# Layer 3's attention: the output matrix as two float32r parts side by side, and weight tiles of half the size

## Chip, cores and metric

One core of one Trainium2 chip (trn2). The metric is the device time of one execution of the whole program, in microseconds (us).

## The reference

The program is a network of four layers over x (16 batches of 128 tokens, 256 wide), each an attention and a feed-forward part. The change lies in layer 3's attention alone:

```python
ln_out = _ln(hidden_states, ln_w, ln_b)
q = _fp8_linear_pertensor(ln_out, wq, ...)       # 16 heads of 128; k and v likewise, 8 heads each
core = _gqa(_ln(q), _ln(k), v)                   # own attention
qx = _fp8_linear_pertensor(ln_out, wqx, ...)
xout = _gqa(_ln(qx), _ln(kx), vx)                # cross attention, kx and vx from cond @ w_kv_x
cat = jnp.concatenate([core, xout], axis=-1)     # 2 x 2048 wide
catq = _div_clamp_fp8(cat, proj_smooth)          # divide, clip, bfloat16, round to fp8 values
return jnp.einsum('bsi,oi->bso', catq, wproj) * (proj_in_scale * proj_w_scale)
```

It is added to x. catq holds values that bfloat16 holds exactly; wproj is float32, and so has to be cut into parts that the matrix engine's faster types hold.

## The kernel before

The stage `stage_l3_attention` computes row statistics and then runs `Layer3Pass` twice: the own pass (tiles named a3o_...) and the cross pass (a3x_...). Each pass takes the 16 batches one after the other. In a step of the software pipeline four batches are under way at different stages: "a" (attention and output of batch b), "c" (values, centring and turning of the heads of b+1), "p" (projection and statistics of b+2), "r" (rows, rounding of b+3). Two steps form the body of a loop that runs six times; the first and last steps are written out. The order of the tasks in a step is a list written out by hand, OWN_ORDER and CROSS_ORDER. Each engine walks the same list and takes the tasks it has a part in, so the list fixes each engine's queue; semaphores join the queues.

What an engine does per batch:
- TensorE: `project` (six products of 512 columns, 4 or 6 float32r matmuls each, L2846), `project_values` (two), `turn_heads` (L2887), per unit u of 4: `scores` (L2899), `turn_probs` (L2907), `apply` (L2914) and `output` (L2927). `output` multiplies catq (bfloat16, as the stationary operand) with wparts, PARTS = 3 bfloat16 parts of wproj: 4 heads × 3 parts = 12 matmuls of 256 columns per unit, 48 per batch, all summed in o_ps[:, 0:256].
- VectorE: `statistics` (L3090), `deviation` (L3096 to L3107), `maximum` (L3119), `normalise` (L3123, L3126), `round_task` per unit (L2530, L2532, L2534 in the helper, L3135, and L3139, which writes catq), `magic_task` and `quantise` in the own pass (L3073 to L3079), `center_here`, and `add` (L3143), which scales o_ps and adds it to X.
- ScalarE: `exponential` (L2968), `keep` (L2977), `keep_values` (L2983), `affine_task` (L2993), `turned` (L3000), `scale` (L3007).
- GpSimd (POOL): `inverse` (L2810, a power) and 20 `center` instructions (L2819).

`round_task` and `magic_task` use the helper `round_fp8_magic16`: clip, take the exponent bits, make a magic constant, with a drain between dependent instructions. It writes exponent and magic into scratch tiles of their own.

The projections' weights are cut by `Layer3Matrices` into a high and a low float32r part. A tile is 1024 columns of one chunk, TILES = 8 per pass. SP loads tile t into the raw buffer t % 2 when the low part of tile t - 2 is made (`sp_load`, L2568), ScalarE makes the high part (`act_high`, L2574, L2576), VectorE the low part (`dve_low`, L2582, L2585). For the own pass this stands between the first two steps (`cut_weights`); tiles 0 and 1 are loaded before the row statistics. The cross pass's tiles are cut in the own pass's last two batches, one tile in each of the four `next_weights` calls of a batch. On SP's queue the own tiles come first, then wproj, then the cross tiles.

wproj is loaded over the tile qk and cut in `cut_output`, after the second step: ScalarE casts a half to bfloat16, VectorE subtracts, for two parts in two halves, the last subtraction writing the third part; four casts (L3022) and four subtractions (L3156). ScalarE's first `affine` and TensorE's first `output` wait for all four.

Of the kernel before, what the change touches and what calls it, by code (L numbers as in the profile page):

```python
# [2525 lines left out]
def round_fp8_magic16(nc, v16, exponent, magic):  # L2526


    v = nc.vector
    v.tensor_scalar(v16, v16, -FP8_MAX, FP8_MAX, ALU.max, ALU.min)  # L2530
    v.drain()
    v.tensor_scalar(exponent.bitcast(I16), v16.bitcast(I16), EXPONENT_BITS >> 16, None, ALU.bitwise_and)  # L2532
    v.drain()
    return v.tensor_scalar(magic, exponent, 2.0 ** -6, 1.5 * 2.0 ** 4, ALU.max, ALU.mult)  # L2534


class Layer3Matrices:
# [3 lines left out]
    TILES = 8  # L2541

    def __init__(self, nc, st):
# [3 lines left out]
        self.wraw = st.sb("wraw", [P, 2, 1024])  # L2547
# [7 lines left out]
    def tile(self, t):  # L2555


        own, c, k = t < self.TILES, t % 2, t % self.TILES // 2
        w, n = (self.wq, 1024 * k) if k < 2 else (self.wkv, 1024 * (k - 2))
        name = f"a3_{'own' if own else 'cross'}_{'wq' if k < 2 else 'wkv'}"  # L2560
        variant = max(k - 1, 0) if own else (3 if k < 2 else None)
        scale = None if variant is None else self.in_scale[:, variant, c:c + 1]
        return name, c, n, w[:, 0, c, n:n + 1024], w[:, 1, c, n:n + 1024], scale

    def sp_load(self, sp, dram, t):
        name, c, n, high, low, scale = self.tile(t)
        wait(sp, self.low_ready, t - 1)
        sp.dma_start(self.wraw[:, t % 2, :], dram[name][:, c, n:n + 1024]).then_inc(self.wraw_in[t % 2], 16)  # L2568
# [23 lines left out]
class Layer3Pass:  # L2592
# [15 lines left out]
        ("a", "turn", 0), ("c", "center here", 2), ("p", "keep", 1), ("p", "project", 1), ("c", "center", 1),  # L2608
        ("r", "turn", 1), ("a", "turned", 0), ("a", "normalise", 1), ("p", "project", 2), ("a", "next weights", 0),
# [3 lines left out]
        ("a", "normalise", 2), ("p", "keep", 3), ("a", "scores", 3), ("a", "next weights", 1), ("a", "turn", 2),  # L2613
# [3 lines left out]
        ("a", "round", 1), ("c", "affine", 1), ("a", "next weights", 2), ("a", "apply", 2), ("p", "statistics", 3),  # L2617
# [32 lines left out]
    def run(self):  # L2650
# [7 lines left out]
        with Stage(nc, self.name) as st:  # L2658
# [87 lines left out]
            def half(t, h):  # L2746
                return t[:, 8 * h:8 * h + 8, :].rearrange("p k n -> p (k n)")
# [588 lines left out]
```

## Time and profile before

| | us |
|---|---|
| median of 3 runs | 2940.05 |
| lowest, highest | 2937.6, 2942.43 |
| the profiled execution | 2937.88 |
| its span in the trace | 2936.1 |
| own pass of layer 3, first power of GpSimd to last add | 1517.4 to 2002.9 |
| cross pass, likewise | 2024.0 to 2469.5 |

| engine | busy us in the span | share |
|---|---|---|
| TensorE matmul (PE) | 2291.1 | 78% |
| TensorE weight load (PEld), beside it | 1674.8 | 57% |
| VectorE (DVE) | 1847.2 | 63% |
| ScalarE (ACT) | 1493.4 | 51% |
| GpSimd (POOL) | 1495.4 | 51% |

The span runs from the program's first to its last instruction in the trace; times of rows count from its start. Busy time is that of instructions on an engine's data path: drains, semaphores and branches are not in it, so an engine can be held up without being busy. The mean granted clock of TensorE is 0.897 of full speed.

### The profile page before, as it was taken

The page shows a single profiled execution, that of the slowest core. Times are in us where ns is not written, and L with a number is a line of the kernel's source. Part 1 is how long each engine was busy: PE and PEld are TensorE (multiplying, and loading weights), DVE is VectorE, ACT ScalarE, POOL GpSimd, SP SyncE. Part 2 cuts the span into 40 slices and gives each one's busy share as a digit, 9 for nine tenths or more (in the row PEclk, how much of TensorE's full clock was granted, in tenths as well). Part 3 has the DMA queues.
Part 4 walks back from the last instruction along what each step waited for, and adds up shares of the span by engine and source line. Part 5 has one row for each costly group of instructions (what it writes and reads, how often), then busy time and mean ns, then how long its engine had stood idle before and what let it go on. Part 6 is the DMA issues. An engine that isn't in the chain of part 4 may idle for free. (4 is left out here: it accounts for less than half of the span.)

```text
span 2936.1 us, 46383 instructions
## 1 busy us (share of the span) xinstructions
PE 2291.1 (78%) x14566; PEld 1674.8 (57%) x14574; DVE 1847.2 (63%) x3739; ACT 1493.4 (51%) x3353; POOL 1495.4 (51%) x1487
## 2 busy tenths in 40 slices
PE   4788233685897667679739999976999996999997
PEld 2333012344654433268527777764888884788885
DVE  3777378564545535345557888865888875666565
ACT  0667252573120026534348888864888874344443
POOL 5442000631000144158337888863888883788882
PEclk9999665796999769979869999997999997899999
DMA  5232100443021223323220000001000000334343
GB/s 126 66 86 69 52 0 7 141 146 124 34 113 65 52 58 87 76 79 97 67 87 1 0 0 0 0 30 54 6 5 5 4 1 18 89 113 114 101 113 92
DMA packets 119750, 174.63 MB, mean 59 GB/s; under 512 B 25389, under 2 KB 79693, under 8 KB 116383
## 3 DMA queue, kind: packets, MB, share of 16 engines
q1 hardware_dynamic: 119583, 172.53, 20.7%
q8 instruction: 90, 1.47, 0.2%
q14 instruction: 77, 0.63, 0.1%
HBM read 122.49 MB, written 11.48 MB: 46 GB/s over the span
## 5 line engine op out<-in xcount | busy, mean ns | idle before, releaser
L478 DVE TENSOR_REDUCE a_mraw<-a_first_ps 128x4 f32<-128x1024 f32 (+1 forms) x256 | 310.4, 1221 | 148.6 <-PE a_first_ps L329 148.2
L386 ACT ACTIVATE a_et<-a_second_ps 128x1024 f32<-128x1024 f32 x256 | 262.1, 1024 | 160.4 <-PE a_second_ps L347 158.3
L2819 POOL TENSOR_SCALAR a3o_raw<-a3o_raw,a3o_mu,a3o_dev 128x128 f32<-128x128 f32 x320 | 304.6, 964 | 4.8 <-issue 4.8
L2819 POOL TENSOR_SCALAR a3x_raw<-a3x_raw,a3x_mu,a3x_dev 128x128 f32<-128x128 f32 x320 | 283.6, 899 | 4.8 <-issue 4.8
L1669 DVE TENSOR_TENSOR f3e_hidden_low<-f3e_hidden,f3e_hidden_high 128x512 fp32r<-128x512 f32 x96 | 115.9, 1207 | 126.3 <-ACT f3e_hidden_high L1627 125.9
L1538 POOL TENSOR_TENSOR f3e_product<-f3e_silu,f3e_up 128x512 f32<-128x512 f32 x96 | 143.4, 1496 | 73.2 <-PE f3e_u_ps L1554 46.0
L364 PE MATMUL a_o_ps<-a_et,a_vt 128*32 128x256 f32 x2048 | 167.5, 399 | 7.4 <-ACT a_osb L416 6.2
L347 PE MATMUL a_second_ps<-a_qs,a_ks 64*128 64x256 bf16 (+2 forms) x896 | 117.6, 298 | 65.2 <-ACT a_et L386 55.7
L329 PE MATMUL a_first_ps<-a_ks,a_qs 64*128 64x256 bf16 (+2 forms) x1280 | 123.1, 267 | 19.1 <-DMA a_ks<-a_parts 10.3
L347 PEld LDWEIGHTS a_second_ps<-a_qs,a_ks 64*128 64x128 bf16 (+1 forms) x896 | 42.0, 96 | 165.1 <-ACT a_et L386 129.5
L1620 ACT ACTIVATE f3e_silu<-f3e_g_ps 128x512 f32<-128x512 f32 x96 | 57.4, 598 | 144.3 <-PE f3e_g_ps L1554 137.3
L1663 DVE TENSOR_TENSOR f3e_hidden<-f3e_product,f3e_spread 128x512 f32<-128x512 f32 x96 | 125.0, 1303 | 7.0 <-DMA f3e_spread<-f3e_shares 7.0
L2810 POOL TENSOR_TENSOR a3o_dev<-a3o_var,a3o_minus_half 128x24 f32<-128x24 f32 x16 | 68.6, 4285 | 116.4 <-DVE a3o_var L3107 116.4
L145 POOL MEMSET a2s_half<- 128x16 f32 x1 | 0.1, 112 | 220.3 <-POOLq L43 220.3
L2968 ACT ACTIVATE a3x_weights<-a3x_s_ps,a3x_nmax 128x128 f32<-128x128 f32 x256 | 91.1, 378 | 33.3 <-DVE a3x_nmax L3119 33.0
L2810 POOL TENSOR_TENSOR a3x_dev<-a3x_var,a3x_minus_half 128x24 f32<-128x24 f32 x16 | 68.9, 4304 | 70.5 <-DVE a3x_var L3107 70.5
L2846 PE MATMUL a3x_p_ps<-a_wkv,a3x_ctx_parts 128*128 128x512 f32 x384 | 103.6, 413 | 0.0
L2968 ACT ACTIVATE a3o_weights<-a3o_s_ps,a3o_nmax 128x128 f32<-128x128 f32 x256 | 93.0, 411 | 19.2 <-DVE a3o_nmax L3119 19.0
L2846 PE MATMUL a3o_p_ps<-a_wq,a3o_xq 128*128 128x512 f32 x256 | 79.1, 442 | 26.7 <-ACT a3o_vv L2983 17.5
L2927 PE MATMUL a3x_o_ps<-a3x_wparts,a3x_catq 128*128 128x256 bf16 x768 | 96.1, 276 | 2.0 <-DVE a3x_catq L3139 2.0
L329 PEld LDWEIGHTS a_first_ps<-a_ks,a_qs 64*128 64x128 bf16 (+1 forms) x1280 | 71.8, 100 | 45.3 <-issue 16.5
L2927 PE MATMUL a3o_o_ps<-a3o_wparts,a3o_catq 128*128 128x256 bf16 x768 | 94.9, 274 | 1.9 <-DVE a3o_catq L3139 0.7
(547 smaller groups left out, 6829.9 us busy)
## 6 DMA issues: line engine op xcount, KB each, us to landing
f_w<-in_f_w SPq DMA_DIRECT2D x16, 1216.0 KB, 8.6
a_qs<-a_parts SPq DMA_DIRECT2D x144, 128.0 KB, 2.4
f_raw<-in_f_w SPq DMA_DIRECT2D x60, 256.0 KB, 3.3
a_ks<-a_parts SPq DMA_DIRECT2D x96, 128.0 KB, 2.4
f3e_spread<-f3e_shares SPq DMA_DIRECT2D x64, 192.0 KB, 3.0
f2e_spread<-f2e_shares SPq DMA_DIRECT2D x36, 256.0 KB, 3.4
f3e_spread<-f3e_shares SPq DMA_DIRECT2D x64, 128.0 KB, 3.0
f_raw<-in_f_w SPq DMA_DIRECT2D x60, 128.0 KB, 3.3
```

The source lines that it names most:

```text
L329: last = nc.tensor.matmul(self.first_ps[:, g % 2, u, c * N:c * N + N], self.queries(p, self.ROWS, b, tq, rows), self.keys(p, self.ROWS, b, ...
L347: last = nc.tensor.matmul(out, self.keys(p, self.ROWS_WITH_MAXIMA, b, t, rows), self.queries(p, self.ROWS_WITH_MAXIMA, b, tq, slice(0, N)) ...
L364: last = nc.tensor.matmul(self.o_ps[32 * j:32 * j + 32, columns], self.vt[:, b // 2 % self.NV, b % 2, c, self.block(k, j), :], self.et[:, ...
L386: self.nc.scalar.activation(self.et[:, g % self.WAVES_HELD, :, :], self.second_ps[:, :, :], ACT.Exp, scale=self.scale).then_inc(self.e_rea ...
L478: v.tensor_reduce(out, self.first_ps[:, g % 2, :, :].rearrange("p u (c n) -> p u c n", n=N), AX.X, ALU.max).then_inc(self.max_taken, 1)
L1538: nc.gpsimd.tensor_tensor(product[:, n % self.PRODUCTS, :], silu[:, n % 2, :], up[:, n % 2, :], ALU.mult).then_inc(product_ready, 1)
L1663: nc.vector.tensor_tensor(hidden[:, n % 3, :], product[:, n % self.PRODUCTS, :], spread[:, n % self.SPREAD, :], ALU.mult).then_inc(hidden_ ...
L2810: nc.gpsimd.tensor_tensor(dev[:, :], var[:, :], minus_half[:, :], ALU.pow)
L2819: mm = nc.gpsimd.tensor_scalar(head, head, mu[:, h:h + 1], dev[:, h:h + 1], ALU.subtract, ALU.mult)
L2846: mm = nc.tensor.matmul(out, lhs, rhs, start=(i == 0), stop=(i == len(pairs) - 1))
L2927: mm = nc.tensor.matmul(o_ps[:, 0:D], catq[:, u % 2, h, :], wparts[:, p, 4 * u + h, :], start=(u == 0 and h == 0 and p == 0), stop=(u == U ...
L2968: mm = nc.scalar.activation(weights[:, u % 2, h, :], s_ps[:, h, :], ACT.Exp, bias=nmax[:, u % 2, h:h + 1], accum_out=total[:, u % 2, h:h + 1])
```

## The change

- The output matrix becomes two float32r parts, side by side in the tile wparts [128, 16, 2, 256]. catq is float32r. `output` makes one matmul of 512 columns per head, 4 per unit and 16 per batch, into all 512 columns of o_ps; `add` adds both halves to X, one after the other with a drain between them. `cut_output` has two casts and two subtractions.
- Weight tiles have 512 columns, TILES = 16; `next_weights` takes two tiles per call. TensorE's `project` waits for the tiles of each unit by itself (`2 * r + 2` for every r).
- `round_fp8_magic16` makes the exponent in place in magic, and `round_task` uses part of the same magic tile as `magic_task`.
- Both ORDER lists are new. In the own pass, by engine: TensorE's row turn 1 goes ahead of turn probs 0; VectorE's round 2 ahead of statistics 3; ScalarE and GpSimd as before. In the cross pass TensorE's project, apply, scores and output tasks change places; ScalarE takes exponential 1 ahead of turned 0, and keeps earlier; VectorE takes statistics 2 ahead of maximum 3, statistics 4 and 5 ahead of rounds 2 and 3. The starts on VectorE (maximum 0, normalise 0, maximum 1) stay.

```diff
-def round_fp8_magic16(nc, v16, exponent, magic):
+def round_fp8_magic16(nc, v16, magic):
...
-    v.tensor_scalar(exponent.bitcast(I16), v16.bitcast(I16), EXPONENT_BITS >> 16, None, ALU.bitwise_and)
+    v.tensor_scalar(magic.bitcast(I16), v16.bitcast(I16), EXPONENT_BITS >> 16, None, ALU.bitwise_and)
     v.drain()
-    return v.tensor_scalar(magic, exponent, 2.0 ** -6, 1.5 * 2.0 ** 4, ALU.max, ALU.mult)
+    return v.tensor_scalar(magic, magic, 2.0 ** -6, 1.5 * 2.0 ** 4, ALU.max, ALU.mult)
...
-    TILES = 8
+    TILES = 16
+    N = 512
...
-        self.wraw = st.sb("wraw", [P, 2, 1024])
+        self.wraw = st.sb("wraw", [P, 2, self.N])
...
-            catq = sb("catq", [P, 2, 4, P], BF16)
-            wparts = sb("wparts", [P, PARTS, 16, D], BF16)
+            magic = sb("magic", [P, 4, 2, P], BF16)
+            cmagic = magic[:, 0:2, :, :].rearrange("p k c n -> p (k c) n")
+            catq = sb("catq", [P, 2, 4, P], F32R)
+            wparts = sb("wparts", [P, 16, 2, D], F32R)
...
-                        if isinstance(b, int) and b == 0 and r % 2 == 0:
-                            mats.ready(pe, own, r + 2)
+                        if isinstance(b, int) and b == 0:
+                            mats.ready(pe, own, 2 * r + 2)
...
                         for h in range(4):
-                            for p in range(PARTS):
-                                mm = nc.tensor.matmul(o_ps[:, 0:D], catq[:, u % 2, h, :], wparts[:, p, 4 * u + h, :],
-                                                      start=(u == 0 and h == 0 and p == 0),
-                                                      stop=(u == U - 1 and h == 3 and p == PARTS - 1))
+                            mm = nc.tensor.matmul(o_ps[:, :], catq[:, u % 2, h, :],
+                                                  wparts[:, 4 * u + h, :, :].rearrange("p k n -> p (k n)"),
+                                                  start=(u == 0 and h == 0), stop=(u == U - 1 and h == 3))
...
-                        for p in range(2):
-                            for h in range(2):
-                                if p:
-                                    act.wait_ge(part_left, h + 1)
-                                nc.scalar.copy(half(wparts[:, p, :, :], h), half(wproj, h)).then_inc(part_taken, 1)
+                        for h in range(2):
+                            nc.scalar.copy(wparts[:, 8 * h:8 * h + 8, 0, :], wproj[:, 8 * h:8 * h + 8, :]
+                                           ).then_inc(part_taken, 1)
...
-                            t = mats.TILES + 4 * (b - B + 2) + j
+                            t = mats.TILES + 8 * (b - B + 2) + 2 * j
...
                             mats.act_high(act, t)
+                            mats.act_high(act, t + 1)
...
+                        v.scalar_tensor_tensor(cols(self.X, b), o_ps[:, D:2 * D], out_scale[:, 0:1], cols(self.X, b),
+                                               ALU.mult, ALU.add)
+                        v.drain()
                         v.scalar_tensor_tensor(cols(self.X, b), o_ps[:, 0:D], out_scale[:, 0:1], cols(self.X, b),
                                                ALU.mult, ALU.add).then_inc(added, 1)
...
-                        for p in range(2):
-                            for h in range(2):
-                                dve.wait_ge(part_taken, 2 * p + h + 1)
-                                out = half(wproj if p == 0 else wparts[:, 2, :, :], h)
-                                v.tensor_tensor(out, half(wproj, h), half(wparts[:, p, :, :], h),
-                                                ALU.subtract).then_inc(part_left, 1)
+                        for h in range(2):
+                            dve.wait_ge(part_taken, h + 1)
+                            v.tensor_tensor(wparts[:, 8 * h:8 * h + 8, 1, :], wproj[:, 8 * h:8 * h + 8, :],
+                                            wparts[:, 8 * h:8 * h + 8, 0, :].bitcast(F32),
+                                            ALU.subtract).then_inc(part_left, 1)
...
-                            mats.dve_low(dve, mats.TILES + 4 * (b - B + 2) + j)
+                            t = mats.TILES + 8 * (b - B + 2) + 2 * j
+                            mats.dve_low(dve, t)
+                            mats.dve_low(dve, t + 1)
```

## Rows read from the trace of the kernel before

**Rows 1.** Three stretches: length; busy PE, PEld, DVE, ACT, POOL (x instructions); PEclk, DMA share, GB/s
```profile
1461.00:1503.04 42.04, 2.70 (x6) 1.45 (x6) 15.17 (x29) 12.32 (x17) 3.02 (x2) 0.50 0.35 115
1576.00:1942.40 366.40, 345.56 (x2209) 275.89 (x2208) 305.63 (x982) 303.61 (x959) 306.08 (x286) 1.00 0.00 0
2078.10:2416.80 338.70, 338.66 (x2288) 295.90 (x2288) 273.12 (x909) 277.27 (x882) 288.23 (x286) 1.00 0.02 4
```

**Rows 2.** In order of time, own pass: VectorE, last ScalarE; start, length, [idle before]
```profile
1745.87 0.48 DVE L3143 SCALAR_TENSOR_TENSOR X<-a3o_o_ps,a3o_out_scale,X 128x256 f32 x1
...
1748.53 0.18 DVE L3123 RECIPROCAL a3o_inv_total<-a3o_total 128x4 f32<-128x4 f32 x1 [1.25 <-ACT a3o_weights L2968]
...
1773.67 0.48 DVE L3143 SCALAR_TENSOR_TENSOR X<-a3o_o_ps,a3o_out_scale,X 128x256 f32 x1
...
1777.38 0.18 DVE L3123 RECIPROCAL a3o_inv_total<-a3o_total 128x4 f32<-128x4 f32 x1 [2.20 <-ACT a3o_weights L2968]
...
1802.52 0.48 DVE L3143 SCALAR_TENSOR_TENSOR X<-a3o_o_ps,a3o_out_scale,X 128x256 f32 x1
...
1773.97 1.28 ACT L2983 ACT_TABLE_LOAD   x1 [2.42 <-PE a3o_p_ps L2846]
```

**Rows 3.** In order of time, cross pass, VectorE, one batch
```profile
2211.14 0.18 DVE L3123 RECIPROCAL a3x_inv_total<-a3x_total 128x4 f32<-128x4 f32 x1 [1.57 <-ACT a3x_weights L2968]
...
2212.51 0.69 DVE L3119 TENSOR_REDUCE a3x_nmax<-a3x_s_ps 128x4 f32<-128x512 f32 x1 [0.42 <-PE a3x_s_ps L2899]
...
2214.97 0.18 DVE L3123 RECIPROCAL a3x_inv_total<-a3x_total 128x4 f32<-128x4 f32 x1 [0.36 <-ACT a3x_weights L2968]
...
2222.24 0.39 DVE L2530 TENSOR_SCALAR a3x_cat<-a3x_cat 128x512 bf16<-128x512 bf16 x1 [0.60 <-ACT a3x_cat L3007]
```

**Rows 4.** In order of time, cross pass, TensorE
```profile
2174.11 1.47 PE L2927 MATMUL a3x_o_ps<-a3x_wparts,a3x_catq 128*128 128x256 bf16 x12
2175.42 1.10 PE L2914 MATMUL a3x_av_ps<-a3x_probst,a3x_vv 128*128 128x256 f32 x4
...
2186.62 1.16 PE L2846 MATMUL a3x_p_ps<-a_wq,a3x_xq 128*128 128x512 f32 x4
2187.62 1.05 PE L2914 MATMUL a3x_av_ps<-a3x_probst,a3x_vv 128*128 128x256 f32 x4
```

**Rows 5.** Instructions of three lines: count, ns min/median/max, first and last start
```profile
L3139 DVE TENSOR_TENSOR a3o_catq<-a3o_cat,a3o_cmagic x64: 424/429/518, 1565.6 to 2000.4; 128x512 bf16<-128x512 bf16 x64
...
L3079 DVE TENSOR_TENSOR a3o_xq<-a3o_value,a3o_magic x16: 943/951/952, 1478.1 to 1901.0; 128x768 fp32r<-128x768 bf16 x16
...
L3126 DVE TENSOR_TENSOR a3o_weights<-a3o_weights,a3o_inv_total x64: 691/696/909, 1551.1 to 1990.9; 128x512 f32<-128x512 f32 x64
```

**Rows 6.** In order of time, own pass's start, VectorE's weight cuts
```profile
1478.94 2.47 DVE L2585 SCALAR_TENSOR_TENSOR a_wq<-a_wraw,a_in_scale,a_wq 128x1024 fp32r<-128x1024 f32 x2
...
1501.76 1.28 DVE L2585 SCALAR_TENSOR_TENSOR a_wkv<-a_wraw,a_in_scale,a_wkv 128x1024 fp32r<-128x1024 f32 x1 [2.10 <-ACT a_wkv L2576]
```

**Rows 7.** DMA issues by tile: count, size, median us to landing
```profile
a_qs<-a_parts SPq DMA_DIRECT2D x144, 128.0 KB, 2.4
f_raw<-in_f_w SPq DMA_DIRECT2D x60, 256.0 KB, 3.3
...
a_wraw<-in_a_own_wkv SPq DMA_DIRECT2D x4, 512.0 KB, 4.2
```

**Rows 8.** Float32r casts and subtractions of 512, another stage: ns min/median/max
```profile
L1627 ACT CAST f3e_hidden_high<-f3e_hidden x96: 619/622/624, 2549.6 to 2914.3; 128x512 fp32r<-128x512 f32 x96
...
L1669 DVE TENSOR_TENSOR f3e_hidden_low<-f3e_hidden,f3e_hidden_high x96: 677/1227/1426, 2550.3 to 2914.9; 128x512 fp32r<-128x512 f32 x96
```

**Rows 9.** The output matrix's cut on VectorE, own pass: ns min/median/max
```profile
L3156 DVE TENSOR_TENSOR a3o_qk<-a3o_qk,a3o_wparts x2: 2284/2304/2325, 1516.9 to 1519.1; 128x2048 f32<-128x2048 f32 x2
```

**Rows 10.** In order of time, own pass's last batch: VectorE, ScalarE
```profile
1995.38 1.22 DVE L2582 TENSOR_TENSOR a_wkv<-a_wraw,a_wkv 128x1024 fp32r<-128x1024 f32 x1
...
1996.00 1.06 ACT L2574 CAST a_wkv<-a_wraw 128x1024 fp32r<-128x1024 f32 x1
```

More of the change, by code:

```diff
@@ L2555, in tile @@
     def tile(self, t):
+        N = self.N
         own, c, k = t < self.TILES, t % 2, t % self.TILES // 2
-        w, n = (self.wq, 1024 * k) if k < 2 else (self.wkv, 1024 * (k - 2))
-        name = f"a3_{'own' if own else 'cross'}_{'wq' if k < 2 else 'wkv'}"
-        variant = max(k - 1, 0) if own else (3 if k < 2 else None)
+        w, n = (self.wq, N * k) if k < 4 else (self.wkv, N * (k - 4))
+        name = f"a3_{'own' if own else 'cross'}_{'wq' if k < 4 else 'wkv'}"
+        variant = max(k // 2 - 1, 0) if own else (3 if k < 4 else None)
         scale = None if variant is None else self.in_scale[:, variant, c:c + 1]
-        return name, c, n, w[:, 0, c, n:n + 1024], w[:, 1, c, n:n + 1024], scale
+        return name, c, n, w[:, 0, c, n:n + N], w[:, 1, c, n:n + N], scale
     def sp_load(self, sp, dram, t):
@@ L2567, in sp_load @@
         wait(sp, self.low_ready, t - 1)
-        sp.dma_start(self.wraw[:, t % 2, :], dram[name][:, c, n:n + 1024]).then_inc(self.wraw_in[t % 2], 16)
+        sp.dma_start(self.wraw[:, t % 2, :], dram[name][:, c, n:n + self.N]).then_inc(self.wraw_in[t % 2], 16)
     def act_high(self, act, t):
@@ L2607 @@
         ("a", "maximum", 1), ("r", "value", 0), ("a", "scores", 1), ("p", "statistics", 0), ("a", "exponential", 1),
-        ("a", "turn", 0), ("c", "center here", 2), ("p", "keep", 1), ("p", "project", 1), ("c", "center", 1),
-        ("r", "turn", 1), ("a", "turned", 0), ("a", "normalise", 1), ("p", "project", 2), ("a", "next weights", 0),
[3 rows of a table removed]
-        ("a", "normalise", 2), ("p", "keep", 3), ("a", "scores", 3), ("a", "next weights", 1), ("a", "turn", 2),
[3 rows of a table removed]
-        ("a", "round", 1), ("c", "affine", 1), ("a", "next weights", 2), ("a", "apply", 2), ("p", "statistics", 3),
[3 rows of a table removed]
-        ("p", "statistics", 5), ("a", "next weights", 3), ("a", "scale", 3), ("p", "inverse", 0), ("a", "output", 2),
-        ("p", "deviation", 0), ("c", "affine", 4), ("c", "turn", 5), ("a", "add", 0), ("c", "affine", 5),
-        ("a", "output", 3),
+        ("r", "turn", 1), ("c", "center here", 2), ("p", "keep", 1), ("a", "turn", 0), ("c", "center", 1),
+        ("p", "project", 1), ("a", "turned", 0), ("a", "normalise", 1), ("p", "project", 2),
+        ("a", "next weights", 0), ("p", "keep", 2), ("p", "statistics", 1), ("a", "scores", 2), ("r", "value", 1),
+        ("a", "maximum", 2), ("a", "turn", 1), ("a", "exponential", 2), ("c", "turn", 0), ("p", "statistics", 2),
+        ("a", "turned", 1), ("c", "center", 3), ("a", "apply", 0), ("r", "magic", 0), ("a", "scale", 0),
+        ("p", "project", 3), ("a", "normalise", 2), ("p", "keep", 3), ("a", "scores", 3), ("a", "next weights", 1),
[3 rows of a table added]
+        ("a", "turn", 3), ("a", "round", 1), ("c", "affine", 1), ("a", "next weights", 2), ("a", "apply", 2),
[3 rows of a table added]
+        ("c", "turn", 4), ("p", "statistics", 5), ("a", "next weights", 3), ("a", "scale", 3), ("p", "inverse", 0),
+        ("a", "output", 2), ("p", "deviation", 0), ("c", "affine", 4), ("c", "turn", 5), ("a", "add", 0),
+        ("c", "affine", 5), ("a", "output", 3),
     ]
@@ L2627 @@
         ("c", "keep values", 0), ("a", "normalise", 0), ("c", "project values", 1), ("c", "center", 0),
-        ("c", "keep values", 1), ("a", "maximum", 1), ("a", "scores", 1), ("r", "value", 0), ("a", "turn", 0),
-        ("r", "quantise", 0), ("a", "turned", 0), ("p", "project", 0), ("a", "exponential", 1),
-        ("c", "center here", 2), ("a", "apply", 0), ("p", "keep", 0), ("a", "normalise", 1), ("p", "project", 1),
[13 rows of a table removed]
+        ("c", "keep values", 1), ("a", "maximum", 1), ("a", "scores", 1), ("r", "value", 0), ("p", "project", 0),
+        ("r", "quantise", 0), ("a", "exponential", 1), ("a", "turn", 0), ("a", "turned", 0), ("c", "center here", 2),
[14 rows of a table added]
     ]
@@ L2672, in run @@
                 value16 = sb("value16", [P, 4, 2, P], BF16)
-                exponent = sb("exponent", [P, 4, 2, P], BF16)
-                magic = sb("magic", [P, 4, 2, P], BF16)
             else:
@@ L2744, in run @@
             U, L, M = self.UNITS, self.LN_UNITS, 2
-            def half(t, h):
-                return t[:, 8 * h:8 * h + 8, :].rearrange("p k n -> p (k n)")
             def steps(engine, tasks, cut_weights=None, cut_output=None):
@@ L2987, in affine_task @@
                         if isinstance(b, int) and b == 0 and m == 0:
-                            act.wait_ge(part_left, 4)
+                            act.wait_ge(part_left, 2)
                         act.wait_ge(heads_turned, at_batch(b, L, m + 1))
@@ L3067, in magic_task @@
                         round_fp8_magic16(nc, *(t[:, :, :, :].rearrange("p k c n -> p (k c n)")
-                                                for t in (value16, exponent, magic)))
+                                                for t in (value16, magic)))
                     def quantise(b, k):
@@ L3131, in round_task @@
                         dve.wait_ge(scaled, at_batch(b, U, u + 1))
-                        c16, e16, m = (flat(t) for t in (cat16[:, u % 2, :, :], cexponent[:, :, :], cmagic[:, :, :]))
-                        round_fp8_magic16(nc, c16, e16, m)
+                        c16, m = flat(cat16[:, u % 2, :, :]), flat(cmagic)
+                        round_fp8_magic16(nc, c16, m)
                         v.drain()
```

4 lines of the change are left out of this document (1 added, 3 removed), and 42 rows, old and new, of tables (CROSS_ORDER, OWN_ORDER).

## The prediction

> **What bounds the kernel now.** I went from the stages inward. First the busy time of each engine in stretches [rows 1]: the change touches only layer 3's attention, which runs as an own pass and a cross pass over 16 batches. In the own pass's steady stretch no engine is full: of 366.4 us TensorE has 345.6 busy, GpSimd 306.1, VectorE 305.6, ScalarE 303.6. In the cross pass's, TensorE has 338.66 of 338.70. So the cross pass is bound by TensorE, and a cheaper product looks like a gain there. Busy time leaves out the drains between VectorE's dependent instructions, so I next read VectorE in order of time over single batches. One batch ends where X is written. In the own pass batches take 27.80 and 28.85 us in turn, a loop body holding two [rows 2]. In the first VectorE stands idle for 1.25 us, waiting for ScalarE's exponentials of unit 0, whose maximum it has just made, and otherwise for two waits of under 0.3 us. In the second the wait is 2.20 us, as ScalarE loads its table in between (1.28 us). Everything else is work and drains. The own pass is bound by VectorE's chain, and its wait has nothing else to fill it.
>
> In the cross pass the same reading finds four waits in 26.05 us: 1.57 for the exponentials of unit 0, 0.42 for TensorE's scores of unit 1, which need those exponentials, 0.36 and 0.60 for later ones [rows 3]. So VectorE is occupied for about 23.0 us of 26.05. The first two waits, 2.0 us, are a round trip VectorE to ScalarE (to TensorE) and back; the new order leaves that start as it is (maximum 0, normalise 0, maximum 1). The other two could be filled.
>
> **TensorE's part.** 12 products of 256 bf16 columns take 1.31 us from their start to that of the next group, four 512-column float32r products 1.00 us [rows 4]. Per batch 4 × 1.31 = 5.24 us become 4 × 1.00 = 4.0: 1.25 us less. In the cross pass TensorE's work would fall from 26.05 to 24.8.
>
> **VectorE's part.** catq is written as float32r, not bf16. The bf16 subtraction takes 0.43 us; bf16 in and float32r out takes 0.95 for 768 elements, and a plain float32 product of 512 takes 0.69 [rows 5]. The last two lie on one line, 0.26 us for 256 elements, so I take 0.69 for catq too: 0.26 more, four times a batch, 1.0 us. The add becomes two passes of 0.48 with a drain between them [rows 2]: at least 0.40, at most 0.65, taken as 0.55. The magic constants in place and the shared scratch keep shapes and types: nothing, and no wait, as all of it is VectorE's, in order. Sum: 1.55 us more per batch. GpSimd's centring loses up to 1.0 us of shared time, but it is idle 4 to 5 us per batch now, 60.3 us in 13 batches and 50.5 in the cross pass's 13 [rows 1]: hidden.
>
> **Steady steps.** Own pass, plain batch: VectorE's chain has no slack, 27.80 + 1.55 = 29.35. Batch with the table load: there exponential 0 waits for TensorE's value product and the load, not for the maximum, so the add's 0.55 hides, and the output products before it are 0.31 shorter: 28.85 + 1.0 − 0.3 = 29.55. Mean +1.13, bounds 0.7 and 1.6; The steady stretch holds 13 periods (286 GpSimd instructions, 22 a batch) and one more comes before it, 14: +16. Moving the row turn, and round 2 ahead of statistics 3, changes none of the waits named.
> Cross pass: TensorE would allow 24.8, VectorE needs 23.0 + 1.55 + 2.0 = 26.55. VectorE becomes the bound and the period grows by 0.5 in spite of the cheaper products, if the order fills both other waits perfectly; 14 periods, +7 (−4 to +14).
>
> **Own pass's start.** Eight weight tiles become sixteen of half the size, still with two raw buffers. Before, VectorE cuts the first two from 1478.94, 2.47 us long, and the last from 1501.76 to 1503.04 [rows 6]: the six tiles that are not there yet take three rounds of the two buffers, 7.2 us each (load 4.2, two cuts, and a queue behind the other buffer). Now fourteen are not there: seven rounds. A 512 KB tile lands 4.2 us after its issue, a 256 KB load elsewhere 3.3, a 128 KB one 2.4 [rows 7]; I take 3.1, between the last two and nearest to its own size. ScalarE's cast of 512 takes 0.62, VectorE's subtraction 0.68 undisturbed [rows 8]. A round is 3.1 + 0.62 + 0.68 + 0.06 = 4.46, seven are 31.2, from about 1480.2: the cut ends near 1511.4, +8.5 (bounds: landing after 2.4 and 4.2 us, +3.5 and +16). The finer readiness waits of TensorE give nothing, as ScalarE's keep of the first projection and VectorE's rows stand behind the whole cut in their queues. The output matrix's cut halves: two casts and two subtractions of 2.3 us instead of four each [rows 9], some 4.4 us less on VectorE; but the step it lies in is held by GpSimd, whose 20 centrings follow a variance made before that cut. I take 1 us for it in each pass. The matrix's load, queued on SP behind the last tile, starts some 10 us later and has some 13 us until it is needed: hidden.
>
> **Own pass's end.** The cross pass's weights are cut in the last two batches, now two tiles per call, so each call empties both buffers. Calls 2 and 3 lie close: in the last batch VectorE's low part of call 2 starts at 1995.38 and ScalarE's call 3 at 1996.00 [rows 10]; the batch before is alike. Before, call 3's buffer had long been filled. Now its loads are issued only after call 2's low parts (about 1.4 us from their start) and land 3.1 us later: ScalarE stands some 3 to 4 us in call 3, and scale 3, round 3 and output 3 are queued behind it. +3.5 and +4.0, bounds 4 and 10 together: +7.5.
>
> **Sum.** 7.5 + 16 + 7.5 for the own pass, −1 + 7 + 0.5 (last round and add) for the cross pass: +37.5 on the profiled execution's 2937.9 (span 2936.1), 2975.4. The median of the runs lies 2.2 above it: **2977**.
>
> **The rivals.** A difference under about 0.2% (6 us) can't be told from none here.
> (a) The weight cuts are hidden: loads land early enough, or the start is held by something else. For it: the DMA engines' share is 0.35 there [rows 1]. Against it: ScalarE and VectorE wait for exactly these loads. +22.5: 2962.
> (b) The cross pass stays with TensorE: its VectorE waits all shrink, because they only echo TensorE's fullness. Then 24.8 per batch, −17.5 in place of +7: +13, 2953. Against it: the 1.57 us wait starts right after VectorE's own maximum.
> (c) The other side: VectorE's added 1.55 us hides in both passes and TensorE's queue sets both. Its place is VectorE's idle time in each batch; it decides from the point where 1.5 us of it can be filled. −17.5 twice, +14 at the edges: −21, 2919. For it: the busy times [rows 1]; against it: the 1.25 us wait of the own pass, after rows has already been put in it.
> (d) The longer subtraction is held up by GpSimd. A float32r subtraction of the same size takes 0.68 at best and 1.23 in the median in another stage, beside GpSimd's float32 work [rows 8]. Against it: beside the centring a two-source instruction of 512 has a median of 0.696 and a minimum of 0.691 [rows 5]. If it came to 1.23, 0.8 × 4 = 3.2 us per batch, about 3060. The Trainium skill, "SBUF — State Buffer", section "SBUF: two separate sides", calls the pair of ports that VectorE's two-source instructions share with GpSimd an exclusive lock, the loser of which "fully blocks"; by that rule this rival would be the forecast, and the own and cross rows here speak against VectorE being the loser.
>
> **How the numbers follow.** Forecast 0.60, (a) 0.12, (b) 0.12, (c) 0.10, (d) 0.06. The range, 2950 to 2997, holds the forecast with most of its bounds, (a) and (b). Faster: (c) and a little of (b), 0.11; same: the low ends of (b), 0.04; slower: the rest, 0.85.
>
> **What would show it.** Right: catq near 0.69 us; output groups of four starting 1.0 us apart from the next; own batches near 29.4, cross ones near 26.5 with TensorE no longer full; the last low part of the own weights near 1511; ScalarE waiting 3 us or more for a load in call 3. Wrong: cross batches under 26.0, own ones under 28.5, or a start no later than before.

## The result, and the profile after

The kernel after takes 2979.84 us in the median of 4 runs (2976.11 to 2981.99), the one before 2938.82 (2937.13 to 2942.43): ratio 1.0137, 95% interval [1.0119, 1.0154]. (The ratios here are the recorded ones of the two kernels' runs; they lie up to 0.0012 away from the quotients of the medians.) The forecast was 2977 and slower. The profiled execution took 2981.99 us, its span is 2980.2, 44.1 more than before.

Where that went, from the starts of GpSimd's inverses, VectorE's adds and the statistics that open the stage, in us:

| stretch | before | after | difference | forecast |
|---|---|---|---|---|
| all stages ahead of layer 3's attention | 1455.4 | 1458.7 | +3.3 | 0 |
| statistics to the own pass's first inverse | 62.0 | 70.6 | +8.6 | +8.5 |
| own pass, first inverse to second | 27.0 | 25.1 | −1.9 | −1 |
| own pass, 14 periods | 398.2 | 415.0 | +16.8 | +16 |
| last inverse to last add, own pass | 59.9 | 68.4 | +8.6 | +7.5 |
| to the cross pass's second inverse | 47.6 | 46.3 | −1.3 | −1 |
| cross pass, 14 periods | 367.0 | 377.5 | +10.5 | +7 |
| last inverse to last add, cross pass | 52.0 | 51.4 | −0.6 | +0.5 |
| the rest | 467.1 | 467.2 | +0.1 | 0 |

The first line is not of the change: over all fourteen kernels profiled here, which are the same up to that point, it lies between 1454.8 and 1460.1. Without it the span grew by 40.8, which agrees with the medians' 41.0.

The busy time in the two steady stretches of the kernel after (columns as in [rows 1]):

```profile
1587.10:1969.40 382.30, 333.74 (x1793) 254.22 (x1793) 325.79 (x995) 303.63 (x960) 313.75 (x287) 1.00 0.00 0
2112.70:2461.60 348.90, 337.88 (x1870) 271.33 (x1870) 293.97 (x923) 272.30 (x882) 287.07 (x287) 1.00 0.01 4
```

TensorE has 337.9 of 348.9 us in the cross pass, where it had all but 0.04 of 338.7 [rows 1]. It has become free and the pass longer. In the own pass it lost some 12 us of work and the pass grew all the same. VectorE's busy time per own batch went from 23.5 to 25.1.

Own pass in order of time, VectorE:

```profile
1734.50 0.48 DVE L3138 SCALAR_TENSOR_TENSOR X<-a3o_o_ps,a3o_out_scale,X 128x256 f32 x1
...
1737.85 0.18 DVE L3118 RECIPROCAL a3o_inv_total<-a3o_total 128x4 f32<-128x4 f32 x1 [1.28 <-ACT a3o_weights L2964]
...
1764.13 0.48 DVE L3138 SCALAR_TENSOR_TENSOR X<-a3o_o_ps,a3o_out_scale,X 128x256 f32 x1
1764.70 0.48 DVE L3141 SCALAR_TENSOR_TENSOR X<-a3o_o_ps,a3o_out_scale,X 128x256 f32 x1
...
1767.35 0.18 DVE L3118 RECIPROCAL a3o_inv_total<-a3o_total 128x4 f32<-128x4 f32 x1 [1.25 <-ACT a3o_weights L2964]
...
1793.53 0.48 DVE L3138 SCALAR_TENSOR_TENSOR X<-a3o_o_ps,a3o_out_scale,X 128x256 f32 x1
```

Add to add, 29.63 and 29.40 us, where it was 27.80 and 28.85 [rows 2]. The wait for unit 0's exponentials is 1.25 us at 1767.35 as before: VectorE's wait kept its size and its work grew. In the batch with the table load (that from 1734.50) the wait fell from 2.20 to 1.28, since the maximum now comes so late that the load lies almost wholly ahead of it. The two adds start 0.57 us apart, at 1764.13 and 1764.70.

Cross pass, VectorE, all its waits of over 0.14 us in one batch:

```profile
2277.32 0.18 DVE L3118 RECIPROCAL a3x_inv_total<-a3x_total 128x4 f32<-128x4 f32 x1 [1.57 <-ACT a3x_weights L2964]
...
2278.53 0.69 DVE L3114 TENSOR_REDUCE a3x_nmax<-a3x_s_ps 128x4 f32<-128x512 f32 x1 [0.27 <-PE a3x_s_ps L2896]
...
2299.28 0.21 DVE L3091 TENSOR_TENSOR a3x_mu<-a3x_stats 128x24 f32<-128x24 f32 x1 [0.16 <-issue]
```

The waits of 1.57 us and the one behind it are there, 0.36 and 0.60 [rows 3] are gone: the new list filled them, and 26.8 us a batch is VectorE's work plus a round trip. TensorE's group of four products takes 1.01 us from start to start in the rows below, and 1.03 in the median of the cross pass, where twelve took 1.31 [rows 4]:

```profile
2268.31 1.17 PE L2923 MATMUL a3x_o_ps<-a3x_wparts,a3x_catq 128*128 128x512 f32 x4
2269.32 0.60 PE L2884 MATMUL a3x_t_ps<-a3x_ident,a3x_raw 128*128 128x128 f32 x4
```

The subtraction that writes catq takes 0.696 us in the median against 0.429 [rows 5], in both passes and beside GpSimd (count, ns min/median/max):

```profile
L3134 DVE TENSOR_TENSOR a3o_catq<-a3o_cat,a3o_magic x64: 691/696/701, 1575.6 to 2034.4; 128x512 fp32r<-128x512 bf16 x64
L3134 DVE TENSOR_TENSOR a3x_catq<-a3x_cat,a3x_magic x64: 691/696/786, 2097.5 to 2510.5; 128x512 fp32r<-128x512 bf16 x64
```

GpSimd pays as well. Three centrings, the first with VectorE idle, the second with the bfloat16 subtraction inside it (kernel before), the third with the float32r one inside it (from 2237.03 to 2237.73):

```profile
2080.16 0.78 POOL L2816 TENSOR_SCALAR a3x_raw<-a3x_raw,a3x_mu,a3x_dev 128x128 f32<-128x128 f32 x1
2097.54 1.03 POOL L2819 TENSOR_SCALAR a3x_raw<-a3x_raw,a3x_mu,a3x_dev 128x128 f32<-128x128 f32 x1
2237.02 1.30 POOL L2816 TENSOR_SCALAR a3x_raw<-a3x_raw,a3x_mu,a3x_dev 128x128 f32<-128x128 f32 x1
```

Lengths on GpSimd are rough in this profile, but the three sizes are the usual ones of their kind in the cross pass. In the own pass GpSimd's busy time per batch went from 23.5 to 24.1 us, which its idle time holds.

The cut of the own pass's weights on VectorE, and the landing of a tile of 256 KB:

```profile
1482.38 1.41 DVE L2587 SCALAR_TENSOR_TENSOR a_wq<-a_wraw,a_in_scale,a_wq 128x512 fp32r<-128x512 f32 x2
...
1511.77 0.75 DVE L2587 SCALAR_TENSOR_TENSOR a_wkv<-a_wraw,a_in_scale,a_wkv 128x512 fp32r<-128x512 f32 x1 [1.88 <-ACT a_wkv L2578]
1514.18 0.75 DVE L2587 SCALAR_TENSOR_TENSOR a_wkv<-a_wraw,a_in_scale,a_wkv 128x512 fp32r<-128x512 f32 x1 [1.66 <-ACT a_wkv L2578]
```

```profile
a_wraw<-in_a_own_wkv SPq DMA_DIRECT2D x8, 256.0 KB, 2.7
```

The last low part ends at 1514.93, 56.2 us after the statistics, where it ended 47.6 after them [rows 6]. A buffer's round, from one load's issue to the next one's, is 4.2 us: 2.7 landing, 0.72 on ScalarE, 0.75 on VectorE. The second buffer falls behind, and its last tile waits 1.66 us for ScalarE, which waits for its load. At the end of the own pass, ScalarE in call 3 of the last two batches:

```profile
1996.43 1.33 ACT L2578 ACTIVATE a_wq<-a_wraw,a_in_scale 128x512 fp32r<-128x512 f32 x2 [3.17 <-DMA a_wraw<-in_a_cross_wq]
...
2030.21 0.62 ACT L2576 CAST a_wkv<-a_wraw 128x512 fp32r<-128x512 f32 x1 [3.18 <-DMA a_wraw<-in_a_cross_wkv]
```

These are 3.17 and 3.18 us for loads that were not issued until call 2 had emptied the buffers. The granted clock of TensorE is lower there too. The own pass's last step, the kernel before first, then the kernel after:

```profile
1972.40:2002.40 30.00, 19.61 (x112) 15.71 (x110) 17.89 (x37) 16.13 (x56) 0.00 (x0) 0.83 0.17 53
2003.10:2037.30 34.20, 20.83 (x80) 15.91 (x79) 19.75 (x43) 16.61 (x60) 0.00 (x0) 0.70 0.19 61
```

### The profile page after: what moved, and what is told of

It reads as the page before. It is cut to its first block and busy times, and to the rows that moved or that the text cites. A ratio compares the mean times of both kernels' runs of the same rounds, so it can differ in the third digit from the quotient of the medians.

```text
span 2980.2 us, 44437 instructions
## 1 busy us (share of the span) xinstructions
PE 2281.7 (77%) x13542; PEld 1624.7 (55%) x13550; DVE 1892.5 (64%) x3783; ACT 1484.1 (50%) x3365; POOL 1498.9 (50%) x1487
## 5 line engine op out<-in xcount | busy, mean ns | idle before, releaser
L386 ACT ACTIVATE a_et<-a_second_ps 128x1024 f32<-128x1024 f32 x256 | 262.1, 1024 | 165.2 <-PE a_second_ps L347 163.1
L2816 POOL TENSOR_SCALAR a3o_raw<-a3o_raw,a3o_mu,a3o_dev 128x128 f32<-128x128 f32 x320 | 312.2, 988 | 4.8 <-issue 4.8
L1620 ACT ACTIVATE f3e_silu<-f3e_g_ps 128x512 f32<-128x512 f32 x96 | 57.4, 598 | 144.1 <-PE f3e_g_ps L1554 137.1
L2964 ACT ACTIVATE a3o_weights<-a3o_s_ps,a3o_nmax 128x128 f32<-128x128 f32 x256 | 93.0, 409 | 27.8 <-DVE a3o_nmax L3114 27.5
L2923 PE MATMUL a3o_o_ps<-a3o_wparts,a3o_catq 128*128 128x512 f32 x256 | 79.7, 433 | 28.1 <-DVE a3o_catq L3134 28.1
L2896 PE MATMUL a3o_s_ps<-a3o_qk 128*128 128x128 f32 x512 | 75.6, 293 | 22.1 <-ACT a3o_weights L2964 21.0
```

Source lines behind the costliest of these rows:

```text
L386: self.nc.scalar.activation(self.et[:, g % self.WAVES_HELD, :, :], self.second_ps[:, :, :], ACT.Exp, scale=self.scale).then_inc(self.e_rea ...
L2816: mm = nc.gpsimd.tensor_scalar(head, head, mu[:, h:h + 1], dev[:, h:h + 1], ALU.subtract, ALU.mult)
L2964: mm = nc.scalar.activation(weights[:, u % 2, h, :], s_ps[:, h, :], ACT.Exp, bias=nmax[:, u % 2, h:h + 1], accum_out=total[:, u % 2, h:h + 1])
```

## The experiments

The theory: VectorE's chain of work, drains and the round trip to ScalarE sets the steady period in both passes, and every weight tile pays its load's latency. The rivals are that the period follows TensorE or the lists, and that the edges are hidden or held otherwise. Each kernel's periods, means of five own batches without and six with the table load (plain, load) and of ten cross batches, and the start (statistics to first inverse) and end of the own pass. The periods move by up to 0.03 us with the instruction from which one counts:

| kernel | median us, ratio [95% interval] | plain | load | cross | start | end |
|---|---|---|---|---|---|---|
| before | | 27.78 | 28.86 | 26.08 | 62.0 | 59.9 |
| after | 2979.8, 1.0137 [1.0119, 1.0154] | 29.38 | 29.66 | 26.79 | 70.6 | 68.4 |
| e1 bfloat16 catq and parts | 2949.8, 1.0027 [1.0016, 1.0038] | 28.40 | 28.60 | 26.04 | 70.6 | 66.9 |
| e2 one add | 2971.4, 1.0108 [1.0089, 1.0127] | 28.90 | 29.6 | 26.44 | 71.1 | 68.1 |
| e3 e1 with four buffers | 2931.8, 0.9965 [0.9954, 0.9976] | 28.38 | 28.64 | 26.00 | 57.4 | 59.4 |
| e4 before, tiles of 512 | 2952.5, 1.0049 [1.0030, 1.0067] | 27.83 | 28.90 | 26.05 | 71.1 | 65.3 |
| e5 before, two adds | 2948.8, 1.0033 [1.0020, 1.0045] | 28.30 | 28.82 | 26.38 | 62.5 | 62.2 |
| e6 after, old lists | 2984.6, 1.0160 [1.0143, 1.0177] | 29.43 | 29.64 | 27.03 | 70.7 | 69.3 |
| e7 before, new lists | 2948.5, 1.0027 [1.0015, 1.0040] | 27.83 | 28.86 | 26.58 | 63.9 | 60.7 |
| e8 before, exponential first | 2966.9, 1.0096 [1.0079, 1.0113] | 30.33 | 30.32 | 26.09 | 62.3 | 58.9 |
| e9 cheap products alone, old lists | 2943.9, 1.0012 [1.0002, 1.0021] | 27.80 | 28.50 | 25.93 | 70.8 | 64.8 |
| e10 the same, new lists | 2934.9, 0.9982 [0.9972, 0.9992] | 27.83 | 28.50 | 25.70 | 70.4 | 63.9 |
| e11 before, four buffers of 512 | 2932.0, 0.9968 [0.9956, 0.9980] | 27.82 | 28.84 | 26.04 | 56.8 | 60.2 |
| e12 before, six buffers of 512 | 2928.9, 0.9955 [0.9941, 0.9968] | 27.80 | 28.86 | 26.04 | 52.9 | 60.2 |

(Of e2's load batches one of 30.9 us is left out; just ahead of it, from 1672.6 to 1675.8, TensorE's granted clock was 0.50.)

**e1, the float32r write taken back.** Edit to the kernel after:

```diff
-            catq = sb("catq", [P, 2, 4, P], F32R)
-            wparts = sb("wparts", [P, 16, 2, D], F32R)
+            catq = sb("catq", [P, 2, 4, P], BF16)
+            wparts = sb("wparts", [P, 16, 2, D], BF16)
```

> The kernel after, with catq and the two parts of the output matrix in bfloat16 (the third part, which bfloat16 would need, is left out). TensorE has the same 16 products of 512 columns; VectorE's subtraction that writes catq falls back to 0.43 us. Theory (VectorE's chain sets the steady period in both passes): 4 x 0.26 = 1.0 us less per batch, own 29.4 and 29.6 to about 28.4 and 28.6, cross 26.8 to 25.8; some 28 batches, -28 us, 2952. Rival (the queues' new order or TensorE's waits set the period): periods stay within 0.2 us, 2980.

(The subtraction of `cut_output` drops its bitcast with it.) Own batches fell by 0.98 and 1.06, the cross batches by 0.75, the whole by 30 us. In the cross pass a quarter of the 1.04 (four times 0.26) is absorbed. TensorE has the same columns, but not the same time: its groups of bfloat16 follow each other after 0.87 us in place of 1.01, as in these rows of e9, which has the same products.

```profile
2236.50 1.03 PE L2923 MATMUL a3x_o_ps<-a3x_wparts,a3x_catq 128*128 128x512 bf16 x4
2237.37 1.04 PE L2884 MATMUL a3x_t_ps<-a3x_ident,a3x_raw 128*128 128x128 f32 x8
```

So e1 relieves both engines, and alone it does not say which of them counted. e9 below takes more off TensorE and nothing off VectorE; its plain own batches are those of the kernel before. In these the gain of e1 is VectorE's.

**e2, the second add taken away.**

```diff
-                        v.scalar_tensor_tensor(cols(self.X, b), o_ps[:, D:2 * D], out_scale[:, 0:1], cols(self.X, b),
-                                               ALU.mult, ALU.add)
-                        v.drain()
```

> The kernel after, with one add instead of two (the product with the second part is not added to X). Theory: cross batches 0.55 us shorter (26.8 to 26.25); own batches without the table load 0.55 shorter (29.4 to 28.85), those with it unchanged (29.6), as there the exponential waits for the table load and not for the maximum; 14 x 0.55 + 7 x 0.55 = -11.6 us, 2968. Rival (the add hides): 2980.

Plain own batches fell by 0.48, load batches were unchanged, as expected. The cross batches fell by 0.35, not 0.55; e1 against e10, the same edit with bfloat16 parts, gives 0.34.

**e3, four buffers.** To e1:

```diff
-        self.wraw = st.sb("wraw", [P, 2, self.N])
+        self.wraw = st.sb("wraw", [P, 4, self.N])
...
-        wait(sp, self.low_ready, t - 1)
+        wait(sp, self.low_ready, t - 3)
```

with the buffer and its semaphore chosen by t % 4, and four tiles loaded ahead of the row statistics.

> Kernel e1 with four raw buffers of 512 columns instead of two (they need the room that bfloat16 parts leave; the third part is left out as in e1). Theory (each weight tile pays its load's latency, as two small buffers hold too little in flight): the own pass's last low part ends 8 to 13 us earlier than in e1, the waits of over 3 us in call 3 of the last two batches vanish: -16 to -20 us against e1. Rival (the small tiles' own cost, or something else, holds start and end): within 5 us of e1.

The start is 13.2 us shorter, the end 7.5, the periods between them differ by 0.04 at most; the medians are 18 us apart. The edges are the loads' latency with two small buffers.

**e4, the small tiles alone.** Into the kernel before go the class of tiles, the readiness waits and the two tiles per call of the kernel after.

> The kernel before, with the weight tiles of 512 columns alone (16 tiles, two buffers, two tiles per call). Theory: own pass's start +8.6, its last two batches +8, nothing between them (27.8 and 28.9, cross 26.05): 2939 + 16 = 2955. Rival (the small tiles cost only together with the longer VectorE chain): 2939 to 2944.

The start is 9.1 us longer, about as expected (8.6); the end 5.5, not 8; the steady periods are unchanged. The other 3.1 us of the kernel after's end come with VectorE's longer chain, and its parts do not add up: without the float32r write 66.9 (e1), without the second add 68.1 (e2), without both 63.9 (e10).

**e5, two adds in the kernel before.**

```diff
+                        v.scalar_tensor_tensor(cols(self.X, b), o_ps[:, 0:D], 0.0, cols(self.X, b),
+                                               ALU.mult, ALU.add)
+                        v.drain()
```

> The kernel before, with a second add ahead of the first, of the same size and with the same drain (it adds o_ps times zero, so X stays as it is). Theory: own batches without the table load 27.8 to 28.35, those with it 28.85 as before; cross batches stay at 26.05 to 26.1, as there TensorE sets the period and VectorE's needed 25.0 become only 25.55; 7 x 0.55 = +4 us, 2943. Rival (VectorE's chain sets the cross period already in the kernel before): cross batches 26.6, +12 us, 2951.

The own pass did as told: 28.30 and 28.82. The cross pass did not: 26.38, 0.3 more, with TensorE's work untouched. So the kernel before had no 1 us of slack on VectorE in the cross pass. That spoke for the rival, and it was the first sign of what was wrong in the prediction's account of that pass.

**e6, e7, the lists.** The kernel after with the old lists, and the kernel before with the new ones; no other edit.

> The kernel after, with the two ORDER lists of the kernel before. Theory: own batches as in the kernel after (29.4 and 29.6), since the lists change none of VectorE's waits there; cross batches longer than 26.8, as the waits of 0.36 and 0.60 us that the new list fills come back in part: 27.1 to 27.8, +4 to +14 us, 2984 to 2994. Rival (the new lists are themselves to blame for the longer batches): cross at 26.1 to 26.5, 2970 or less.

> The kernel before, with the two new ORDER lists alone. Theory: own 27.8 and 28.9, cross 26.05 to 26.2 (TensorE is full under either list): 2936 to 2942. Rival (the new lists cost time by themselves): own or cross batches longer by over 0.3 us, 2945 or more.

e6: own batches as after, cross batches 0.24 longer (27.03, just short of the 27.1 expected at least), the medians 4.7 us apart. The new list is worth a little, and it is not to blame. e7 missed: the own pass is as before, but the cross batches are 0.50 longer. VectorE's waits over some eleven of them (us in total, times, longest):

```profile
DVE a3x_inv_total L3123 <- ACT a3x_weights L2968: 18.6, 17, 1.6
DVE a3x_nmax L3119 <- PE a3x_s_ps L2899: 8.3, 22, 0.5
DVE X L3143 <- PE a3x_o_ps L2927: 7.3, 11, 0.7
```

A wait of X on TensorE's last output products is new, 0.7 us in each batch: with twelve products per unit the new cross list brings TensorE to them too late. It pays with the shorter ones (e10 against e9, e6 against after).

**e8, exponential first.**

```diff
-        ("a", "scores", 0), ("c", "keep values", 0), ("a", "maximum", 0), ("c", "project values", 0),
-        ("a", "exponential", 0), ("r", "rows", 0), ...
+        ("a", "scores", 0), ("a", "maximum", 0), ("c", "project values", 0),
+        ("a", "exponential", 0), ("c", "keep values", 0), ("r", "rows", 0), ...
```

> The kernel before, with the own pass's list changed in one place: exponential 0 ahead of keep values 0, as the cross pass's list has it. Theory: ScalarE's table load leaves the loop body, as in the cross pass, or at least no longer stands ahead of exponential 0; each second own batch falls from 28.85 to 27.8: -6 us, 2933. Rival (those batches wait for TensorE's value product): no change, 2939.

Both wrong: own batches became 30.3 us. One of them in order of time, TensorE, ScalarE, VectorE:

```profile
1759.84 1.83 PE L2846 MATMUL a3o_p_ps<-a_wq,a3o_xq 128*128 128x512 f32 x4 [2.28 <-ACT a3o_vv L2983]
...
1757.61 0.37 ACT L2968 ACTIVATE a3o_weights<-a3o_s_ps,a3o_nmax 128x128 f32<-128x128 f32 x1 [3.50 <-DVE a3o_nmax L3119]
...
1763.63 0.69 DVE L3119 TENSOR_REDUCE a3o_nmax<-a3o_s_ps 128x4 f32<-128x512 f32 x1 [3.54 <-PE a3o_s_ps L2899]
```

ScalarE now stands 3.50 us for the maximum, with keep values queued behind; TensorE's next projection needs that bank and starts 2.28 us late, and scores 1 behind it lets VectorE stand 3.54 us. The values' keep had been filling the time in which the maximum was made. The stall costs a second time. TensorE just behind its idle 2.28 us, then over ten batches:

```profile
1759.84:1762.00 2.16, 2.16 (x7) 1.68 (x8) 0.25 (x1) 0.73 (x2) 1.83 (x3) 0.56 0.00 0
1600.00:1900.00 300.00, 271.60 (x1677) 221.90 (x1674) 231.77 (x749) 236.06 (x740) 230.24 (x218) 0.95 0.00 0
```

The granted clock was 1.00 before the idle time and fell to 0.56 behind it, most of that stretch at the lower of the two levels; over the ten batches it is 0.95, where the kernel before has 1.00. By an estimate from these numbers up to 1.5 us of a batch (0.05 of 30.3) is the clock. The table load did not go away either: six of 1.28 us, now at the exponential.

**e9, e10, the cheap products alone.** e1 and e2 together: bfloat16 catq and parts (the third part left out) and one add. VectorE's work per batch is that of the kernel before, TensorE's is less by four times 1.31 − 0.87, some 1.8 us: more than the change itself saves (four times 1.31 − 1.03, 1.1 us). e9 has the lists of the kernel before, e10 the new ones.

> The kernel after with bfloat16 catq and parts (third part left out), one add (the second part's product is not added) and the lists of the kernel before: VectorE's work per batch is that of the kernel before, TensorE has 16 products instead of 48. Theory, revised after e5 and e7 (in the kernel before VectorE's chain and TensorE hold the cross pass together): cross batches 25.6 to 26.0, own 27.8 and 28.6. Rival, the prediction's reading (TensorE alone holds the cross pass, VectorE needs only 25.0): cross batches 24.8 to 25.2, over 12 us less in the pass than before.

> The same with the new lists, which fill VectorE's waits in the cross pass better. Theory: VectorE's chain again, e1's cross batches (25.9 and 26.2) less the add's 0.55: 25.3 to 25.6; own 27.85 and 28.6; -11 us against e1, 2938. Rival (TensorE's waits in the new list hold it): cross within 0.2 us of e1's.

e9 is the one that decides. One cross batch of it on VectorE, add to add, and the busy time of twelve:

```profile
2214.69 0.48 DVE L3138 SCALAR_TENSOR_TENSOR X<-a3x_o_ps,a3x_out_scale,X 128x256 f32 x1
...
2217.45 0.18 DVE L3118 RECIPROCAL a3x_inv_total<-a3x_total 128x4 f32<-128x4 f32 x1 [1.57 <-ACT a3x_weights L2964]
...
2218.67 0.69 DVE L3114 TENSOR_REDUCE a3x_nmax<-a3x_s_ps 128x4 f32<-128x512 f32 x1 [0.27 <-PE a3x_s_ps L2896]
...
2221.17 0.18 DVE L3118 RECIPROCAL a3x_inv_total<-a3x_total 128x4 f32<-128x4 f32 x1 [0.38 <-ACT a3x_weights L2964]
...
2228.44 0.41 DVE L2530 TENSOR_SCALAR a3x_cat<-a3x_cat 128x512 bf16<-128x512 bf16 x1 [0.59 <-ACT a3x_cat L3003]
...
2240.76 0.48 DVE L3138 SCALAR_TENSOR_TENSOR X<-a3x_o_ps,a3x_out_scale,X 128x256 f32 x1
```

```profile
2085.10:2396.30 311.20, 298.85 (x1716) 234.85 (x1727) 252.80 (x841) 255.13 (x816) 265.01 (x264) 1.00 0.02 4
```

TensorE is free (298.9 of 311.2), and VectorE waits as in the kernel before: 1.57, 0.27, 0.38, 0.59. The waits were never echoes of a full TensorE; they are VectorE's round trips through ScalarE in the old list's order. The batch shortened by 0.15 us, not by 1.25 or more. In the kernel before, TensorE's 26.05 and the 25.93 of VectorE's work and round trips were two bounds within 0.15 us of each other.

e10, one batch and the busy time of twelve:

```profile
2216.32 0.48 DVE L3138 SCALAR_TENSOR_TENSOR X<-a3x_o_ps,a3x_out_scale,X 128x256 f32 x1
...
2219.09 0.18 DVE L3118 RECIPROCAL a3x_inv_total<-a3x_total 128x4 f32<-128x4 f32 x1 [1.57 <-ACT a3x_weights L2964]
...
2220.35 0.69 DVE L3114 TENSOR_REDUCE a3x_nmax<-a3x_s_ps 128x4 f32<-128x512 f32 x1 [0.32 <-PE a3x_s_ps L2896]
...
2242.16 0.48 DVE L3138 SCALAR_TENSOR_TENSOR X<-a3x_o_ps,a3x_out_scale,X 128x256 f32 x1
```

```profile
2087.90:2396.40 308.50, 302.27 (x1715) 235.16 (x1726) 257.38 (x841) 252.37 (x816) 266.98 (x264) 1.00 0.02 4
```

The waits of 0.38 and 0.59 are filled, and the batch is only 0.23 shorter, 25.70 where 25.3 to 25.6 was expected: the same 841 instructions on VectorE are busy for 257.4 us, not 252.8, 0.38 per batch. By line it is a shift with a surplus: the clip (L2530) takes 376 ns in the mean, not 322, the magic constant (L2534) 361, not 316, catq's subtraction (L3134) 495, not 429, while L3130 falls from 493 to 425 and L2532 from 338 to 315. Four of each per batch make 0.30 of the 0.38; the rest is not in longer instructions but in fewer that overlap. Why these lines changed was not tried.

**e11, e12, candidates that compute the reference.** The kernel before with e4's tiles and four raw buffers, which take the room of its two of 1024 columns; and with six, in the room that the shared and in-place rounding scratch gives back.

> The kernel before with tiles of 512 columns and four raw buffers, the room of the two of 1024: a candidate that computes the reference. Theory (start and last two batches depend on how soon the next load is issued, and smaller tiles pass on a buffer sooner): start 4 us earlier, last two batches 2 us shorter, -6 us, 2934. Rival (the kernel before is already held by bandwidth there): within 3 us of it.

> The same with six raw buffers, in the room that the shared rounding scratch gives back. Theory: with four in flight the loads follow each other closely, so the start gains 0 to 2 us more: 2932 to 2934. Rival (latency still counts): 4 us or more below e11.

Both beat the kernel before and the one after: 0.9968 and 0.9955. The start did what was expected in e11, 5.2 us earlier, and more than that in e12: another 3.9, where 0 to 2 was expected (the rival, that latency still counts, comes nearer). The own pass's end did not: 60.2 against 59.9. The other gain lies where the code is the same, in the cross pass's last step (columns as in [rows 1], the kernel before first, then e11):

```profile
2441.50:2469.50 28.00, 19.24 (x112) 14.56 (x110) 13.82 (x34) 12.39 (x52) 0.00 (x0) 0.83 0.00 1
```

```profile
2436.80:2461.60 24.80, 15.60 (x112) 12.46 (x110) 13.75 (x34) 12.28 (x52) 0.00 (x0) 1.00 0.00 1
```

The granted clock was 0.83 in the one and 1.00 in the other, the stretch 28 against 24.8 us. Some 3 us of e11's and e12's profiled gain is that. Nothing in the edit bears on this step; whether the higher clock comes with every run of them is not shown.

## Why the prediction was right, and where it was not

The sum, +37.5 forecast and +40.8 measured in the stretches that it names, is nearer than its steps: the cross pass's periods came out 3.5 us above the forecast, the own pass's end 1.1 and its periods 0.8 above, both first periods together 1.2 below and the cross pass's end 1.1 below. To that extent it was luck.

- **Own pass, steady.** The mechanism held: 29.35 and 29.55 were forecast, 29.38 and 29.66 measured. Step by step it is e10's 27.83 and 28.50, the add (+0.57 and +0.10, e1 against e10) and catq (+0.98 and +1.06, after against e1). The load batch lost 0.36 to shorter products (28.86 to 28.50), but those were e10's of bfloat16, 0.87 us a group; what float32r ones give there (forecast 0.3) was not measured by itself. In the load batch the add hides wholly beside the float32r write (e2) and in the kernel before (e5), and 0.10 of it shows between e10 and e1.
- **catq.** 0.69 was read from the rows of a longer float32r write and a float32 instruction of the same size; 0.696 measured. Rival (d) falls: a VectorE held up for half a centring of 0.78 would show instructions of some 1.1 us (an estimate), and beside the centring the minimum is 691 and the maximum 786 ns. It is GpSimd that is held up. A centring alone takes 0.78 us, one with the float32r subtraction inside it 1.30, so it gives up 0.5 of the 0.70 us; with the bfloat16 one inside it, 1.03. The Trainium skill, "SBUF — State Buffer", section "SBUF: two separate sides", says that of the two the one that does not get the shared pair of ports "fully blocks". The trace agrees that one of them pays, and not that it stands for the other's whole length. (d)'s price of about 3060 was too high as well: with 3.2 for catq in the prediction's own sums for the periods it comes to about 3040.
- **Cross pass.** The direction was right, and this is the step that failed: "So the cross pass is bound by TensorE", with VectorE needing 25.0 of 26.05. By e9 VectorE's chain with its round trips asks for 25.93 with the old list, and by e10 for 25.70 with the new one. (Its waits in [rows 3] sum to 2.95, so it was occupied for 23.1 us, not 23.0; the 0.38 us that e10 adds in busy time is some half of the rest.) The prediction took the waits of 0.36 and 0.60 for free to fill; filling them brought 0.23. From 25.70 the add takes 0.34 and catq 0.75, together 1.09 rather than 1.55: two mis-sizings that nearly cancel. 26.55 was forecast and 26.79 measured, +10.5 rather than +7 over 14 periods. TensorE's gain was a little smaller too, 1.03 us a group in the median in place of 1.00.
- **Own pass's start.** +8.5 forecast, +8.6 measured, and e4 puts it on the tiles alone, e3 on the two buffers. The round was 4.2 us and not 4.46 (landing 2.7 for 3.1, cuts 1.47 for 1.30), and the second buffer's lag made up for it.
- **Shorter output cut.** −1.9 and −2.1 in the first periods, forecast 1 each: every kernel with two casts has 25.1 to 25.3 and 23.9 to 24.1 there, every one with four 26.9 to 27.5 and 26.0 to 26.1. In the table the second shows as −1.3 only, since the cross pass's first inverse came 0.8 later behind the own pass's last add.
- **Own pass's end.** +7.5 forecast, +8.6 measured: stalls of 3.2 us in call 3 (3 to 4 forecast). With four buffers the end is back at 59.4 (e3). The tiles alone make 5.5 (e4). The last step's granted clock, 0.83 before and 0.70 after, is not in the prediction's sum; how much of the 8.6 is stall and how much clock is open.
- **Rival (c)**, all of VectorE's new work hidden, falls with e1 and e2; **(b)**, a cross pass that stays with TensorE, with e9; **(a)**, hidden edges, with e3 and e4.

## What to carry to other kernels

An engine that is busy all the time is not therefore the only bound: walk a second engine's queue over one period, add its waits, and ask of each wait whether the full engine ends it or an idle one. Here some 1.8 us of TensorE work were worth 0.15 us (e9), while 1.55 us of VectorE work cost 1.1 us in the cross pass's batches and 1.6 in the own pass's plain ones. A type that is cheaper to multiply can be dearer to write. And when tiles are halved to save room, keep the bytes in flight: the number of buffers has to double.

## What was not expected of the hardware

With VectorE's waits filled, the same 841 instructions were busy for 0.38 us more per batch, 0.30 of it in longer instructions (e9, e10). GpSimd's centring went from 0.78 to 1.30 us with VectorE's float32r subtraction inside it, and that subtraction kept its 0.70. In e8 the granted clock fell from 1.00 to 0.56 behind 2.28 us of idle time on TensorE. The granted clock of the last step was 0.83 or 1.00 for the same code, and the step 28 or 24.8 us long. A 256 KB tile landed after 2.7 us where 512 KB took 4.2 [rows 7].
